# Four rearranged borders in a graph and mixture kernel: hooks ahead of the mixture's first turns, last stores and last statistics per block, column counts on VectorE

## The chip, the cores and the metric

The program runs on one core of one Trainium2 chip. The metric is the device time of one execution in microseconds (us), as the median of several. The engines are named as in the profile: PE is TensorE (PEld its weight loads), DVE is VectorE, ACT is ScalarE, POOL is GpSimd, SP is SyncE, whose queue only issues DMAs here.

## What is computed

6250 nodes of 256 features, 200000 edges for the first layer, 100000 of them for the second. Cut to what matters:

```python
x = x + gnn(layernorm(x))       # agg = segment_sum(x[src], dst); h = agg + x; (h @ W1 + b1) @ W2 + b2
x = x + mixture(layernorm(x))   # 8 experts, all used: three 256x256 layers each, weighted by a softmax gate
x = x + attention(layernorm(x)) # 4 heads, softmax over each node's incoming edges
x = x + top2_ffn(layernorm(x))  # routing by the mean over all nodes, 2 of 8 experts, layernorm after
```

## The kernel before

The nodes lie in NB = 49 blocks of 128. The program is a row of stages, each in its own block with a barrier of all engines at its border: `load_and_sort` (to about 515 us), `first_neighbours` (to 857), `mixture` (to 2957), `attend` (to 5089), then `route` and `experts`.

**Preparation.** `load_and_sort` sorts the edges and builds columns of 128 edges each for the first neighbour sum. Late in it, it counts how many columns start before each block: DVE compares 13 x 50 values per partition (`earlier`, line 754, shown as `prep_keys`), PE sums them over the partitions and over the 13 with 26 matmuls against a column of ones (line 465, into `first_ps`), and DVE works on with the result (`first_last`, line 757). The gathers of keys, and with them everything that follows, wait for what comes out of it.

**The neighbour sum.** POOL gathers 1660 columns of rows: one indirect DMA each (line 1056) fetches 128 node rows, as three bf16 parts of 256, into one of RING = 15 places (`near_rows`). PE adds two columns by six matmuls (line 1072, `sum_rows`) with a mask that DVE has made (line 1089), and DVE adds the result to the accumulator of its block (line 1117). One such pair of columns is a *hook*. PE's sums alternate between two PSUM buffers, so a hook's sum waits for the add of the hook two before. POOL may be 15 columns ahead of PE and then waits on `near.summed`. The first 250 columns are done in `first_neighbours`, where POOL already issues 15 more. The rest is spread over the mixture.

**The mixture** goes by NSB = 7 super blocks of SB = 7 blocks. Ahead of the first one stands a prologue for super block 0, which is: turn (transpose) of the accumulators `h` (`gin_turn` 0 to 3, line 1429), product with the folded GNN weights (`gin` 0 to 6, line 1437), added by DVE to x (lines 1794 and 1720), normalisation (`BN_STATS` line 1728, `BN_AGGR` line 1732, line 1744), turn of the normalised rows (`gate_turn` 0 to 3), gate logits (2), first layer of the first expert (4 wide products, line 1466). Inside a super block come eight experts, then the same steps for the next super block, then the projections of this one for the attention stage. SP loads x (line 1309), h (line 1328) and the weights (line 1337); it stores the projections (lines 1351 and 1352) and x (line 1358).

What sets the order of hooks among these steps is a plan: each step has a weight in `WORK`, and before each step `hooks.upto(...)` emits hooks until their number is the plan's share of the weights so far. PE and DVE run the same plan. FIRST_PLAN covers the prologue with FIRST_HOOKS = 25 hooks; the super blocks have 120 each, the last that has any has 80.

At a super block's end DVE adds expert 7's results for the seven blocks (`add_expert`, line 1830), then takes seven statistics, then the aggregates (`norm_stats`). After the last super block SP waits for all 14 copies of ACT, then loads each block's number into a register and stores its two tiles. POOL makes one all-reduce near that end (line 1410).

```python
WORK = {"layer": 14, "sum": 10, "turn": 8, "gin": 5, "bias_turn": 10, "bias": 7, "logits": 15, "project": 12}
...
            self.upto[name] = hooks * at // total
...
FIRST_PLAN = Plan(gin_spots() + gate_spots() + first_spots(), FIRST_HOOKS)
```

## Time and profile before

| | |
|---|---|
| median of 3 runs | 5442.79 us (5441.46 to 5448.63) |
| the profiled execution | 5456.97 us |
| its span, first to last instruction | 5455.1 us |
| mean granted TensorE clock | 0.812 of full speed |
| busy: PE, DVE, ACT, POOL | 3850.0, 3535.6, 2262.7, 3314.1 us (71, 65, 41, 61%) |
| mean DMA traffic | 144 GB/s |

All rows below are of the one profiled execution, with times from its span's start. Busy time doesn't count waiting, nor the engines' register, branch and semaphore instructions; a matmul's end is modelled. In a timeline, several alike instructions that follow each other stand in one row with their count (x7), and the brackets give the engine's idle time just before and what ended it. A wait for several things is put down to the last. "issue" is idle time in which nothing that the profile shows was awaited.

### The profile page before, as it was taken

To read this page: it belongs to the slowest core of one execution; us is meant where nothing else is said; L and a number is where in the kernel's file an instruction comes from. 1 tells how busy PE (TensorE), PEld (TensorE's weight loads), DVE (VectorE), ACT (ScalarE), POOL (GpSimd) and SP (SyncE) were. 2 spreads that over 40 slices of the span, in tenths; PEclk is the share of its full clock that TensorE was granted. 3 is DMA by queue.
4 is the path that set the end of the run, shared out by engine and by line. 5 is a ranking of instruction groups with operands and counts; after the bars stand their busy time and mean duration, and the time that the engine had idled before them with its cause. 6 is when DMAs were issued, how large, how long until landed. Compare 5 with 4: busy or idle time off the path is not lost. (4 is left out here: it accounts for less than half of the span.)

```text
span 5455.1 us, 102075 instructions
## 1 busy us (share of the span) xinstructions
PE 3850.0 (71%) x20301; PEld 3136.6 (57%) x20302; DVE 3535.6 (65%) x11020; ACT 2262.7 (41%) x6958; POOL 3314.1 (61%) x3372
## 2 busy tenths in 40 slices
PE   0113665788887887879886777777776777777598
PEld 0112224566676666657675666666665666666498
DVE  8996334565565555656555677777777777777576
ACT  2210002334343342424353455565555555555354
POOL 0212776777777777777602777777777777777100
PEclk9555557989999899989898787787777777777799
DMA  2102555666666666666612777777676767666100
GB/s 79 41 31 60 156 157 157 181 181 188 190 185 189 177 197 179 189 193 182 165 46 86 181 185 163 161 165 161 163 163 162 163 164 161 163 163 163 43 21 27
DMA packets 550796, 788.20 MB, mean 144 GB/s; under 512 B 199620, under 2 KB 416043, under 8 KB 550375
## 3 DMA queue, kind: packets, MB, share of 16 engines
q0 software_dynamic: 186624, 552.67, 38.1%
q1 hardware_dynamic: 363876, 232.08, 16.6%
q8 instruction: 124, 2.03, 0.2%
q14 instruction: 172, 1.41, 0.1%
HBM read 739.22 MB, written 38.76 MB: 143 GB/s over the span
## 5 line engine op out<-in xcount | busy, mean ns | idle before, releaser
L1056 POOL DMA_INDIRECT near_rows<-xn_dram,first_nodes x1660 | 1639.6, 988 | 551.7 <-issue 370.8
L2095 POOL DMA_INDIRECT att_gathered<-rows_dram,att_cols x1664 | 1595.8, 959 | 524.1 <-issue 408.0
L2318 PE MATMUL att_sums_ps<-att_gathered,att_is_dst 128*128 128x260 f32 x3328 | 1219.6, 501 | 357.8 <-issue 147.9
L2318 PEld LDWEIGHTS att_sums_ps<-att_gathered,att_is_dst 128*128 128x128 f32 x3328 | 732.8, 244 | 476.8 <-issue 205.9
L2271 ACT ACTIVATE att_gathered<-att_gathered 128x64 f32<-128x64 f32 x3328 | 871.9, 332 | 0.0
L2307 PEld LDWEIGHTS att_node_ps<-keep_node,att_to_edge 128*128 128x128 f32 x3328 | 634.6, 239 | 329.9 <-issue 249.6
L1072 PE MATMUL mix_near_ps<-near_rows,near_is_src 128*128 128x256 bf16 x4230 | 658.9, 284 | 229.7 <-DMA near_rows<-xn_dram,first_nodes 157.8
L2307 PE MATMUL att_node_ps<-keep_node,att_to_edge 128*128 x3328 | 527.5, 268 | 224.9 <-DVE att_to_edge L2120 224.8
L1621 ACT ACTIVATE mix_hidden<-mix_wide,w_bn 128x448 f32<-128x448 f32 x448 | 324.5, 724 | 817.5 <-PE mix_wide L1466 814.4
L1117 DVE TENSOR_TENSOR first_acc<-mix_near_ps,first_acc 128x256 f32 x705 | 297.5, 422 | 532.5 <-PE mix_near_ps L1072 479.7
L1072 PEld LDWEIGHTS mix_near_ps<-near_rows,near_is_src 128*128 128x128 bf16 x4230 | 360.6, 101 | 458.7 <-issue 234.4
L2263 ACT ACTIVATE att_node_ps<-att_scores 128x4 f32<-128x4 f32 x832 | 146.3, 176 | 909.8 <-DVE att_scores L2142 881.5
L2125 DVE TENSOR_SCALAR att_is_dst<-keep_lane,keep_block_base,att_cols 128x128 f32<-128x128 f32 x1664 | 504.9, 355 | 0.0
L2120 DVE TENSOR_SCALAR att_to_edge<-att_rows,keep_node_id 128x256 f32<-128x256 int32 x832 | 301.3, 362 | 283.3 <-issue 277.6
L2158 DVE TENSOR_TENSOR keep_acc<-att_sums_ps,keep_acc 128x260 f32 x832 | 351.1, 422 | 153.3 <-PE att_sums_ps L2318 150.1
L1749 DVE TENSOR_TENSOR mix_h_low<-mix_hidden,mix_h_high 128x448 fp32r<-128x448 f32 x448 | 278.5, 622 | 147.6 <-ACT mix_h_high L1626 141.9
L2149 DVE TENSOR_TENSOR att_gathered<-att_gathered,att_node_ps 128x256 f32<-128x256 f32 x832 | 339.7, 408 | 40.9 <-ACT att_node_ps L2263 40.6
L1089 DVE TENSOR_TENSOR near_is_src<-keep_lane,first_local 128x256 bf16<-128x256 bf16 x830 | 346.8, 418 | 5.8 <-PEq L134 3.3
L437 PE MATMUL prep_turn_ps<-keep_ident,prep_keys 128*128 128x128 f32 x286 | 65.4, 417 | 342.4 <-DVE prep_keys L622 323.9
L1626 ACT CAST mix_h_high<-mix_hidden 128x448 fp32r<-128x448 f32 x448 | 253.8, 567 | 53.9 <-ACT mix_hidden L1621 4.3
L1072 PE MATMUL near_sums_ps<-near_rows,near_is_src 128*128 128x256 bf16 x750 | 187.5, 390 | 122.7 <-DMA near_rows<-xn_dram,first_nodes 67.9
L1466 PE MATMUL mix_sums<-mix_weights_high,mix_h_high 128*128 128x256 f32 x784 | 248.3, 317 | 28.7 <-DVE mix_x_now L1830 28.4
(349 smaller groups left out, 6780.2 us busy)
## 6 DMA issues: line engine op xcount, KB each, us to landing
att_rows<-dst_list SPq DMA_DIRECT2D x832, 128.0 KB
mix_weights<-in_L_ffn_W SPq DMA_DIRECT2D x112, 256.0 KB
att_gathered<-rows_dram,att_cols POOLq DMA_INDIRECT x1664, 2.9
near_rows<-xn_dram,first_nodes POOLq DMA_INDIRECT x1660
mix_weights<-in_L_ffn_Wo SPq DMA_DIRECT2D x56, 256.0 KB
att_cols<-pair_list SPq DMA_DIRECT2D x832, 2.0 KB
xn_dram<-prep_parts SPq DMA_DIRECT2D x7, 1344.0 KB, 5.1
rows_dram<-mix_rows SPq DMA_DIRECT2D x49, 132.0 KB
```

The source lines that it names most:

```text
L1056: pool.indirect_dma_start(out=near.rows[:, t % RING, :], out_offset=None, in_=keep.xn_dram[:, :], in_offset=bass.IndirectOffsetOnAxis(ap=k ...
L1072: last = pe.matmul(sums_ps[at // 2 % 2][:, 0:D], near.is_src[:, at % NEAR_MASKS, :], near.rows[:, at % RING, n * D:(n + 1) * D], start=(d ...
L1089: dve.tensor_tensor(near.is_src[:, slot:slot + 2, :], spread(keep.lane16[:, :].rearrange("p (d c) -> p d c", d=1), every), spread(keep.loc ...
L1621: act.activation(hidden[:, m, here], wide[t % 2][:, 0:HALF], ACT.Relu, bias=keep.bn[:, 2 * n + 1, cols + m:cols + m + 1], scale=keep.bn[:, ...
L2095: pool.indirect_dma_start(out=gathered[:, u, g, :], out_offset=None, in_=keep.rows_dram[:, :], in_offset=bass.IndirectOffsetOnAxis(ap=cols ...
L2120: dve.tensor_scalar(to_edge[:, m, :, :], rows[:, m, :].rearrange("p (q g) -> p g q", g=G), keep.node_id[:, blocks[u]], None, ALU.is_equal) ...
L2125: last = dve.tensor_scalar(is_dst[:, m, g, :], keep.lane[:, :], keep.block_base[:, blocks[u]], cols[:, u, g, 1:2].bitcast(F32), ALU.add, A ...
L2149: dve.tensor_tensor(row, row, spread(p_ps[u % TILES].rearrange("p (h o) -> p h o", o=1), [P, HEADS, DO]), ALU.mult).then_inc(lot0_ready, 1)
L2158: dve.tensor_tensor(here, sums_ps[u % TILES][:, 0:ROW].rearrange("p (b d) -> p b d", b=1), here, ALU.add).then_inc(added, 1)
L2271: last = act.activation(row, row, ACT.Copy, scale=gathered[:, at, 1, D + h:D + h + 1])
L2307: last = pe.matmul(node_ps[u % TILES][:, g * 2 * HEADS:(g + 1) * 2 * HEADS], to_edge[:, u % MASKS, g, :], keep.node[:, blocks[u], :].rearr ...
L2318: last = pe.matmul(sums_ps[u % TILES][:, 0:ROW], is_dst[:, u % MASKS, g, :], gathered[:, u % ASLOTS, g, 0:ROW], start=(g == 0), stop=(g == ...
```

## The change

Four places are changed; what is computed is the same.

- **Column counts.** A DVE reduction adds the 13 comparisons per block first (650 values to 50), and PE then needs 2 matmuls instead of 26.
- **Hooks first.** `WORK` gets an entry `begin` of 64, and FIRST_PLAN starts with it, so that hooks stand ahead of the first turn, both on PE and on DVE. SP issues `load_h(0)` ahead of the seven `load_x(0, ...)`.
- **Last stores.** After the last super block SP loads all block numbers at once and waits for each block's two copies before it stores them.
- **Last statistics.** In every super block the statistics of block b-1 are taken right after expert 7's add of block b; the last one and the aggregates follow.

```diff
+        earlier_sum = found[:, 0, 64:64 + NB + 1]
...
                 for n in range(2):
-                    for j in range(COLS // P):
-                        last = pe.matmul(first_ps[:, n:n + 1], earlier[:, j, n:n + NB], keep.ones[:, 0:1],
-                                         start=(j == 0), stop=(j == COLS // P - 1))
+                    last = pe.matmul(first_ps[:, n:n + 1], earlier_sum[:, n:n + NB], keep.ones[:, 0:1], start=True, stop=True)
...
-                dve.tensor_tensor(earlier, spread(top[:, :].rearrange("p (j b) -> p j b", b=1), every),
-                                  spread(bounds[:, :].rearrange("p (j b) -> p j b", j=1), every), ALU.is_lt).then_inc(earlier_ready, 1)
+                then(dve.tensor_tensor(earlier, spread(top[:, :].rearrange("p (j b) -> p j b", b=1), every),
+                                       spread(bounds[:, :].rearrange("p (j b) -> p j b", j=1), every), ALU.is_lt))
+                dve.tensor_reduce(earlier_sum, earlier.rearrange("p j b -> p b j"), AX.X, ALU.add).then_inc(earlier_ready, 1)
...
-WORK = {"layer": 14, "sum": 10, "turn": 8, "gin": 5, "bias_turn": 10, "bias": 7, "logits": 15, "project": 12}
+WORK = {"layer": 14, "sum": 10, "turn": 8, "gin": 5, "bias_turn": 10, "bias": 7, "logits": 15, "project": 12, "begin": 64}
...
-FIRST_PLAN = Plan(gin_spots() + gate_spots() + first_spots(), FIRST_HOOKS)
+FIRST_PLAN = Plan([("begin", ("begin", 0))] + gin_spots() + gate_spots() + first_spots(), FIRST_HOOKS)
...
+                load_h(0)
                 for b in range(SB):
                     load_x(0, b, block_at(b))
-                load_h(0)
...
-                sp.wait_ge(rows_ready, NSB * 2 * SB)
-                for b in range(SB):
-                    store_rows(b, block_at((NSB - 1) * SB + b))
+                for b, at_block in enumerate(blocks_of(NSB - 1)):
+                    sp.wait_ge(rows_ready, (NSB - 1) * 2 * SB + 2 * b + 2)
+                    store_rows(b, at_block)
...
                 hooks = Hooks(Unit(ALONE, FIRST_HOOKS), FIRST_PLAN, sum_pairs)
+                hooks.upto("begin", 0)
...
-                    add_expert(7, i * S, C_E7, hooks)
-                    norm_stats(1, x_now, i * S, C_E7)
+                    for b in range(SB):
+                        add_expert(7, i * S, C_E7, hooks, (b,))
+                        if b:
+                            take_stats(1, x_now, i * S, C_E7, b - 1)
+                    take_stats(1, x_now, i * S, C_E7, SB - 1)
+                    take_aggr(1)
...
                 hooks = Hooks(Unit(ALONE, FIRST_HOOKS), FIRST_PLAN, take_pairs)
+                hooks.upto("begin", 0)
```

`take_stats` and `take_aggr` are the two halves of the former `norm_stats`, which still calls both for the other normalisation.

PE's queue at the mixture's start, before (`mix_near_ps` is the sum of a hook, six matmuls each; `mix_residual` holds h):

```order
29 L1429 MATMUL mix_turn<-keep_ident,mix_residual 128x128 x4
30 L1072 MATMUL mix_near_ps<-near_rows,near_is_src 128x256 x6
31 L1429 MATMUL mix_turn<-keep_ident,mix_residual 128x128 x4
32 L1072 MATMUL mix_near_ps<-near_rows,near_is_src 128x256 x6
33 L1429 MATMUL mix_turn<-keep_ident,mix_residual 128x128 x4
34 L1072 MATMUL mix_near_ps<-near_rows,near_is_src 128x256 x6
35 L1429 MATMUL mix_turn<-keep_ident,mix_residual 128x128 x2
36 L1072 MATMUL mix_near_ps<-near_rows,near_is_src 128x256 x6
```

and after:

```order
29 L1072 MATMUL mix_near_ps<-near_rows,near_is_src 128x256 x36
30 L1429 MATMUL mix_turn<-keep_ident,mix_residual 128x128 x4
31 L1072 MATMUL mix_near_ps<-near_rows,near_is_src 128x256 x6
32 L1429 MATMUL mix_turn<-keep_ident,mix_residual 128x128 x4
33 L1072 MATMUL mix_near_ps<-near_rows,near_is_src 128x256 x6
34 L1429 MATMUL mix_turn<-keep_ident,mix_residual 128x128 x6
35 L1072 MATMUL mix_near_ps<-near_rows,near_is_src 128x256 x6
36 L1437 MATMUL mix_sums<-w_w,mix_at 128x256 x2
```

Six hooks moved ahead of the first turn; between the turns stand two instead of three.

DVE's queue at the same place, before (the first row adds `w_b` to x, row 1203 makes a mask, `first_acc` is a hook's add):

```order
1202 L1794 TENSOR_TENSOR mix_x_next<-mix_x_next,w_b 128x1792
1203 L1089 TENSOR_TENSOR near_is_src<-keep_lane,first_local 128x256
1204 L1103 TENSOR_LOAD first_meet_block
1205 L1117 ISA
1206 L1117 TENSOR_TENSOR first_acc<-mix_near_ps,first_acc 128x256
1207 L1089 TENSOR_TENSOR near_is_src<-keep_lane,first_local 128x256
1208 L1117 ISA
1209 L1117 TENSOR_TENSOR first_acc<-mix_near_ps,first_acc 128x256
```

and after, from the fourth hook's add on:

```order
1215 L1117 TENSOR_TENSOR first_acc<-mix_near_ps,first_acc 128x256
1216 L1089 TENSOR_TENSOR near_is_src<-keep_lane,first_local 128x256
1217 L1117 ISA
1218 L1117 TENSOR_TENSOR first_acc<-mix_near_ps,first_acc 128x256
1219 L1089 TENSOR_TENSOR near_is_src<-keep_lane,first_local 128x256
1220 L1103 TENSOR_LOAD first_meet_block
1221 L1117 ISA
1222 L1117 TENSOR_TENSOR first_acc<-mix_near_ps,first_acc 128x256
1223 L1802 TENSOR_TENSOR mix_x_next<-mix_x_next,w_b 128x1792
1224 L1089 TENSOR_TENSOR near_is_src<-keep_lane,first_local 128x256
1225 L1117 ISA
1226 L1117 TENSOR_TENSOR first_acc<-mix_near_ps,first_acc 128x256
```

The addition to x now comes behind six adds, with those of the later hooks behind it.

DVE's queue at the last super block's end, before:

```order
2658 L1830 SCALAR_TENSOR_TENSOR mix_x_now<-mix_sums,mix_gate,mix_x_now 128x256 x7
2659 L1728 BN_STATS mix_stats<-mix_x_now 128x6 x7
2660 L1732 BN_AGGR mix_aggr<-mix_stats 128x2 x7
2661 L1742 RECIPROCAL mix_rstd<-mix_std 128x7
2662 L1744 TENSOR_SCALAR mix_rows<-mix_x_now,mix_aggr,mix_rstd 128x256 x7
```

and after:

```order
2669 L1838 SCALAR_TENSOR_TENSOR mix_x_now<-mix_sums,mix_gate,mix_x_now 128x256 x2
2670 L1727 BN_STATS mix_stats<-mix_x_now 128x6
2671 L1838 SCALAR_TENSOR_TENSOR mix_x_now<-mix_sums,mix_gate,mix_x_now 128x256
2672 L1727 BN_STATS mix_stats<-mix_x_now 128x6
2673 L1838 SCALAR_TENSOR_TENSOR mix_x_now<-mix_sums,mix_gate,mix_x_now 128x256
2674 L1727 BN_STATS mix_stats<-mix_x_now 128x6
2675 L1838 SCALAR_TENSOR_TENSOR mix_x_now<-mix_sums,mix_gate,mix_x_now 128x256
2676 L1727 BN_STATS mix_stats<-mix_x_now 128x6
2677 L1838 SCALAR_TENSOR_TENSOR mix_x_now<-mix_sums,mix_gate,mix_x_now 128x256
2678 L1727 BN_STATS mix_stats<-mix_x_now 128x6
2679 L1838 SCALAR_TENSOR_TENSOR mix_x_now<-mix_sums,mix_gate,mix_x_now 128x256
2680 L1727 BN_STATS mix_stats<-mix_x_now 128x6 x2
```

Six of the seven statistics now stand between the adds.

## Rows read from the trace of the kernel before

**Rows 1.** The page's costliest groups: count | busy, mean ns | idle, its releaser

```profile
L1056 POOL DMA_INDIRECT near_rows<-xn_dram,first_nodes x1660 | 1639.6, 988 | 551.7 <-issue 370.8
```

**Rows 2.** Busy us of each engine (instructions), granted clock, DMA share, GB/s

```profile
900.00:950.00 50.00, 43.23 (x274) 35.50 (x274) 30.79 (x79) 20.29 (x32) 38.56 (x38) 0.90 0.59 169
1400.00:1450.00 50.00, 40.56 (x252) 31.25 (x251) 29.43 (x67) 22.11 (x36) 38.42 (x39) 0.97 0.67 194
```

**Rows 3.** Waits, 935 to 2700 us: engine, line, awaited: us in all, times, longest

```profile
PE mix_near_ps L1072 <- DMA near_rows<-xn_dram,first_nodes: 157.8, 201, 3.2
...
POOL near_rows L1056 <- PE mix_near_ps L1072: 133.9, 394, 4.6
```

**Rows 4.** Waits, 2457 to 2700 us, PE alone.

```profile
PE mix_near_ps L1072 <- DMA near_rows<-xn_dram,first_nodes: 3.5, 4, 1.2
```

**Rows 5.** Timeline, mixture's start: start us, duration, engine, line, operation [idle, releaser]

```profile
849.77 0.95 POOL L1056 DMA_INDIRECT near_rows<-xn_dram,first_nodes  x1 [0.30 <-issue]
...
857.82 0.06 DVE L1707 MEMSET mix_eps<- 128x1 f32 x1 [22.28 <-PEq L134]
...
858.14 5.93 SPq L1309 DMA_DIRECT2D mix_x_next<-in_x  x7
865.49 4.51 SPq L1328 DMA_DIRECT2D mix_residual<-first_acc  x7
865.93 2.02 DVE L1794 TENSOR_TENSOR mix_x_next<-mix_x_next,w_b 128x1792 f32<-128x1792 f32 x1 [7.92 <-DMA mix_x_next<-in_x]
...
871.58 1.11 PE L1429 MATMUL mix_turn<-keep_ident,mix_residual 128*128 128x128 f32 x4 [36.61 <-DMA mix_residual<-first_acc]
...
872.48 1.49 PE L1072 MATMUL mix_near_ps<-near_rows,near_is_src 128*128 128x256 bf16 x6
...
874.14 0.95 POOL L1056 DMA_INDIRECT near_rows<-xn_dram,first_nodes  x1 [23.43 <-PE mix_near_ps L1072]
...
876.68 0.82 PE L1072 MATMUL mix_near_ps<-near_rows,near_is_src 128*128 128x256 bf16 x6
```

**Rows 6.** Timeline, end of the counting of columns in the preparation.

```profile
469.61 1.89 DVE L748 TENSOR_REDUCE prep_top<-prep_keys 128x13 f32<-128x1664 f32 x1 [2.15 <-ACT prep_keys L417]
...
472.16 0.84 DVE L754 TENSOR_TENSOR prep_keys<-prep_top,prep_bounds 128x650 f32<-128x650 f32 x1
...
473.05 4.50 PE L465 MATMUL prep_first_ps<-keep_ones,prep_keys 128*49 128x1 f32 x52 [4.05 <-DVE prep_keys L754]
```

**Rows 7.** Busy time from 860 to 900 us, line 1056 (gathers) alone.

```profile
860.00:900.00 40.00, 19.78 (x20) 0.71 0.55 163
```

**Rows 8.** The same for line 1072 (the sums of rows on PE).

```profile
860.00:900.00 40.00, 12.29 (x72) 8.36 (x72) 0.71 0.55 163
```

**Rows 9.** Timeline, the mixture's end and the next stage's first instruction.

```profile
2941.48 0.34 SPq L1351 DMA_DIRECT2D rows_dram<-mix_rows  x1
...
2945.25 0.39 POOL L1410 PARTITION_ALL_REDUCE keep_a_bound<-mix_a_top  x1 [246.33 <-DVE keep_node L1843]
...
2946.93 0.36 DVE L1915 TENSOR_TENSOR keep_node<-keep_node,mix_hidden 128x196 f32<-128x196 f32 x1
...
2950.68 0.44 SPq L1352 DMA_DIRECT2D residual_dram<-mix_residual  x1
2956.63 0.29 SPq L2045 DMA_DIRECT2D att_step_edge<-table_dram  x1
```

**Rows 10.** Timeline, end of the attention stage and start of the routing.

```profile
5087.82 0.42 DVE L2252 COPY keep_node_sum<-att_sums_ps 128x256 f32<-128x256 f32 x1 [1.31 <-PE att_sums_ps L2324]
5089.52 0.41 SPq L2368 DMA_DIRECT2D route_wr<-in_L_ffn_Wr  x1
```

**Rows 11.** Timeline, statistics of the last super block.

```profile
2920.57 2.37 DVE L1728 BATCH_NORM_STATS2 mix_stats<-mix_x_now 128x6 f32<-128x256 f32 x7
```

**Rows 12.** Waits, 2915 to 2921 us, the adds ahead of those statistics.

```profile
DVE mix_x_now L1830 <- PE mix_sums L1466: 2.0, 5, 0.7
```

**Rows 13.** Waits, 1800 to 1830 us, a border between two middle super blocks.

```profile
PE mix_turn L1429 <- DMA mix_residual<-first_acc: 6.6, 1, 6.6
```

10 lines of the change are left out of this document (7 added, 3 removed).

## The prediction, made before the changed kernel ran

> **What bounds the kernel now.** I read the page's list of costliest groups first. One line stands out for the first half of the program: GpSimd (POOL) issues 1660 gathers of 128 node rows each [rows 1], 250 of them in the first stage alone and 15 more issued ahead at its end; the rest, 1395, run beside the mixture. A gather takes 0.95 us and the next follows 0.30 us later, so POOL's own pace is one row of 128 per 1.25 us. The second view is busy time by stretches: in the middle of the mixture POOL is busy 38.4 of 50 us, which is just 0.95 out of each 1.25, so it never pauses; PE is busy 40.6 of 50 [rows 2]. The third view is the waits. From 935 to 2700 us PE waits 201 times, 157.8 us in all, for a gathered row. POOL waits 394 times for PE to free a place in the ring of 15 rows, 133.9 us, but 0.30 of each is the gap that is there anyway: 133.9 - 394 x 0.30 = 15.7 us of real stall [rows 3]. So over most of the mixture the stream of gathers is the bound and PE follows it; only from 2457 us on does PE hardly wait for rows (3.5 us in 243) [rows 4], and there it is PE that sets the pace, after it has arrived on the stream's schedule. After that come a last super block on PE, then the attention stage, on which the change does nothing.
>
> The reader should next look at the mixture's first 20 us [rows 5]. POOL had filled the ring in the stage before (last gather 849.77) and now stands idle until 874.14, because no row is summed before 872.48. PE stands idle until 871.58 for `residual` (the load of h), which SyncE (SP) issues behind seven loads of x. That is the hole at which the largest part of the change aims: 874.14 - 857.82 = 16.3 us in which the bounding engine does nothing and 15 landed rows lie ready.
>
> **Part 1, column counts.** VectorE (DVE) compares 650 values in 0.84 us, then PE runs 26 matmuls in 52 passes for 4.50 us, and DVE goes on when they end at 477.55, 4.55 us after it had ended itself [rows 6]. Everything in this stretch is one chain: POOL's gathers of keys wait for its end, so nothing hides it. New: one reduction of 650 values. The nearest row is the reduction of 1664 in 1.89 us, or 0.74 us by the element; by the 650-value comparison it is 0.84 us [rows 6]. Two matmuls of four passes cost 4 x 4.50/52 = 0.35 us, and 0.1 to 0.3 us go to the hand-overs. New gap: 0.8 + 0.35 + 0.25 = 1.4 us. Gain 4.55 - 1.4 = **3.1 us**; ends 2.7 and 3.5.
>
> **Part 2, six hooks first.** The plan's numbers: work 185 becomes 249, so 25 x 64/249 = 6 of the 25 hooks stand ahead of the first turn, and the count at each later spot is 2 to 3 higher at the turns, equal at the end. On PE's side a hook is six matmuls, 1.49 us at half clock, 0.82 us at full [rows 5]. The first can start when the stage does, at 857.9, since rows and the first masks are there. POOL went on 1.66 us after the first sum began (872.48 to 874.14), so it now goes on at about 859.5: **14.6 us earlier**. On DVE the six adds stand ahead of the addition to x, and the sums alternate between two PSUM buffers, so PE and DVE go hand in hand, 6 x 1.5 = 9 us, until about 867.
>
> SP's order also changes: h is issued first, from 858.1 for about 5 us, and would land near 865 (in before it landed 871.58 - 870.00 = 1.6 us after its last issue), at the latest about 868 with gathers beside it. So PE has no wait left after its hooks. The x loads end their issue at about 869.9 and land 1.9 us later (865.93 - 864.07), at 871.8; DVE's addition of 2.02 us then ends at 873.8 [rows 5]. Behind it in DVE's queue are the adds of hooks 7 and later, which PE needs two hooks on, so PE reaches its fourth turn at about 876, at most 1 us sooner than before (there the hook ahead of the fourth turn starts at 876.68). The weights are issued when they were, at about 870. So the chain of the first block itself starts perhaps 1 us earlier; what it gains is the six hooks that no longer stand in its way, 6 x 0.82 to 6 x 1.49 = 4.9 to 8.9 us until the hook budget is used up.
>
> How much of the 14.6 us does the ring let through? From 860 to 900 us of before POOL issued 20 rows and PE summed 72/3 = 24, so the stream stood 15 + 20 - 24 = 11 rows ahead at 900 [rows 7, 8]. Now 14.6/1.25 = 11.7 more rows are wanted by 900, and the plan has 3 hooks, 6 rows, more summed by the last gate turn: 11 + 11.7 - 6 = 16.7, which is 1.7 more than the ring holds, or 2.1 us of stall, less if PE is a little earlier. I take 1.6. What remains, **13.0 us**, is carried on: PE catches up with the stream in the first super block (40 of 50 us busy in mid-block), and from then on waits for rows as before. Ends: 14.6 if the ring never fills; 4.9 if PE's work is the limit instead.
>
> **Part 3, last stores.** In before SP issues 14 stores from 2941.48 to 2951.12, and the next stage starts at 2956.63 [rows 9]. That first store is issued when the last of ScalarE's 14 copies is there. After, each block's two stores go out as its own copies end, and at 2941.5 only the last two are left: issued by 2942.4, landed by about 2944.3. That clears SP by nearly 9 us. But is SP the last? Its last store should have landed at 2951.12 + 1.9 = 2953.0, 3.6 us before the next stage, while at the end of the attention stage the next stage begins 1.28 us after DVE's last instruction (5088.24 to 5089.52) [rows 10]. So something ends about 2.3 us later than SP's stores, and the only engine with an unlisted tail is POOL: at the mixture's start it had ended its last gather at 850.72, DVE and PE had long been done, and yet the stage began only at 857.82, 7.1 us later [rows 5]. Here POOL's all-reduce ends at 2945.64 [rows 9], and this stays. If POOL's tail is what the border waits for, the stores give **0**. With a tail of 7.1 us the border would be at 2952.7 and the gain 3.9; with SP as the sole cause, DVE's end at 2947.29 plus 3.6 is 2950.9, gain 5.7. I take 0, because the 3.6 us don't fit SP as the last, and keep 5.7 as the other end.
>
> The Trainium skill, "Perfetto Trace Analysis", on GPSIMD instructions, says that such a span in a profile is to be taken as unreliable. By that rule the all-reduce's 0.39 us tells little of when POOL is free, and the forecast stands; read at face value, POOL is done at 2945.64 and the sum would be 5.7 us better. The rows on the mixture's start, where POOL's listed work ends 7.1 us early, agree with the page.
>
> **Part 4, last statistics.** Seven statistics take 2.37 us after the last add [rows 11]. Now six of them stand between adds; DVE waited five times there for PE's sums, 2.0 us in all [rows 12], and six statistics of 0.34 us are 2.0 us, so they just fit. One is left after the last add: 2.37 - 0.34 - 0.4 for the tight fit gives **1.6 us** in the last super block, where PE waits for the normalised rows. In the six other borders it gives nothing: there the turns wait for the load of h, 6.6 us at one of them [rows 13], and that load waits for sums and not for statistics.
>
> **The sum.** 3.1 + 13.0 + 0 + 1.6 = 17.7 us. The profiled execution took 5456.97 us (span 5455.1) and would be at 5439.3; the runs shown have a median of 5442.79, 14.2 lower, and so the forecast is 5442.8 - 17.7 = **5425.1 us**. The extra 14 us lie in the profiled execution alone, and no term above is scaled for them.
>
> **Rivals.**
> (a) The stores pay too. For it: SP's last issue is the latest listed instruction of the stage. Against: the 3.6 us. Time: 5425.1 - 3.9 to - 5.7, about 5420.
> (b) PE is the bound at the start. If the first block's chain, and not the stream, sets when the first super block gets going and PE does not catch up, only the six hooks' 4.9 to 8.9 us are won, say 7. For it: POOL's ring would fill by my own count, and PE is busy 43 of 50 us from 900 to 950 [rows 2]. Against: 157.8 us of waits for rows. Time: 5442.8 - 3.1 - 7 - 1.6 = 5431.1.
> (c) The gain is given back. The ring is full at one of the later borders for longer, or the stretch after 2457 us, where PE sets the pace, swallows the lead. Against: PE gets there on the stream's schedule, and the stream is earlier at every border. Time: 5442.8 - 4.7, about 5438, from parts 1 and 4 alone.
> (d) Slower. At each of the six middle borders the statistics now stand in DVE's queue ahead of expert 7's last adds and of the hook adds that release h. If each border is later by all 2.37 us and PE doesn't make it up, that is 14.2 us against 3.1 + 1.6 + 7: 5442.8 + 2.5 = 5445.3, and more where (c) holds too (5452). It decides from the point where the load of h is issued more than about 1.9 us later after expert 7 than now. Against: DVE is idle there while it waits for PE.
> That the plan doesn't move the hooks is excluded by the order of the built program.
>
> **Chances.** A measurement can tell about 0.2%, 10.9 us, from no change. Forecast (13 to 20 us won) 0.50; (a) 0.21; (b) 0.16; (c) 0.08; (d) 0.05. Faster by over 10.9 us: all of the first two and half of (b), 0.79. Within: 0.17. Slower: 0.04. Range: below, 5442.8 - 3.5 - 14.6 - 2.0 - 5.7 = 5417.0, and the median itself moves by 1 or 2 us; above, (b) with its low end, 5442.8 - 2.7 - 4.9 - 1.0 = 5434.2, plus the same. So 5416 to 5437.
>
> **What the profile after should show.** DVE's next step about 1.4 us after the comparison ended, not 4.6. POOL's first gather of the mixture 1.7 us after the stage's first instruction, and POOL's last gather about 16 us earlier in all (3.1 + 13.0). PE's first turn without a wait for `residual`. SP's last store of the mixture about 1 us after ScalarE's last copy, and the next stage still 11 us after the all-reduce. If the last gather comes only 8 to 12 us earlier, (b) holds; if it comes 16 earlier but the end doesn't, (c). If the distance from the all-reduce to the next stage shrinks, (a).

## The result, and the profile after

The changed kernel takes 5437.4 us in the median of 20 runs (5427.4 to 5444.1), the kernel before 5448.2 us (5440.8 to 5452.8, 20 runs). The ratio is 0.9981, 95% interval 0.9976 to 0.9987: 10.3 us faster, with 7.1 to 13.1 us inside the interval. I had forecast 17.7 us less, 5425.1 us, and a range up to 5437; the time lies just above it. The 20 runs of before also have a median 5.4 us above that of the three that I had, so that of the 12.3 us by which I missed, 5.4 are the starting point and about 7 the gain (10.8 us between the two medians, for 17.7). The 0.4 us beyond the range are less than the shift of the base; the gain itself is where the forecast went wrong.

The profiled execution has a span of 5435.6 us, 19.5 less than before. Where the two traces differ (start of a stage from its first row):

| | before | after | difference |
|---|---|---|---|
| DVE goes on after the column counts | 477.58 | 474.94 | -2.64 |
| first row of the mixture | 857.82 | 853.87 | -3.95 |
| POOL's first gather there, from that row | 16.32 | 1.66 | -14.66 |
| first gate turn, from that row | 35.26 | 39.39 | +4.13 |
| gathers issued in the mixture's first 100 us | 65 | 71 | 6 more |
| POOL's last gather | 2697.97 | 2687.57 | -10.40 |
| last copy of the mixture | 2940.61 | 2927.85 | -12.76 |
| first row of the attention stage | 2956.63 | 2943.85 | -12.78 |
| first row of the routing | 5089.52 | 5069.93 | -19.59 |

The last 6.8 us arise in the attention stage, which the change does not touch; its length has been 2122.8 to 2132.9 us in the 14 traces of this study, so they are scatter. So are some us of the mixture itself: two traces of this one changed kernel differ by 7.1 us in how long after its first row the last copy comes (2074.0 and 2066.9). They may be of different chips: the runs of before have a median of 5448.2 us beside the first and 5437.7 beside the second. But two kernels that are alike up to that copy, `c_after` and `e_noreduce_oldstores`, differ by 4.2 us on one chip (2066.9 and 2071.1). What can be read to a fraction of a us is the prologue and the ends, not the middle.

The column counts, timeline of the changed kernel (start us, duration, engine, line, operation, in brackets the idle time before and its releaser), answering to [rows 6]:

```profile
472.24 0.83 DVE L753 TENSOR_TENSOR prep_keys<-prep_top,prep_bounds 128x650 f32<-128x650 f32 x1
473.11 1.24 DVE L755 TENSOR_REDUCE prep_keys<-prep_keys 128x50 f32<-128x650 f32 x1
...
474.40 0.49 PE L465 MATMUL prep_first_ps<-keep_ones,prep_keys 128*49 128x1 f32 x4 [5.32 <-DVE prep_keys L755]
474.94 0.15 DVE L757 TENSOR_SCALAR prep_first_last<-prep_first_ps 49x2 f32<-49x2 f32 x1 [0.59 <-PE prep_first_ps L465]
```

26 matmuls have become two (four records, 0.49 us), and a reduction of 1.24 us has come in.

The mixture's start, the same view, answering to [rows 5]:

```profile
853.87 0.06 DVE L1708 MEMSET mix_eps<- 128x1 f32 x1 [22.30 <-PEq L134]
...
853.91 2.72 PE L1072 MATMUL mix_near_ps<-near_rows,near_is_src 128*128 128x256 bf16 x12 [22.91 <-PEq L134]
...
855.05 4.98 SPq L1328 DMA_DIRECT2D mix_residual<-first_acc  x7
855.53 0.94 POOL L1056 DMA_INDIRECT near_rows<-xn_dram,first_nodes  x1 [8.76 <-PE mix_near_ps L1072]
...
861.42 5.46 SPq L1309 DMA_DIRECT2D mix_x_next<-in_x  x7
...
863.89 0.66 PE L1429 MATMUL mix_turn<-keep_ident,mix_residual 128*128 128x128 f32 x4 [1.47 <-DMA mix_residual<-first_acc]
...
866.93 0.95 SPq L1337 DMA_DIRECT2D mix_weights<-in_L_ffn_W  x2
...
870.51 2.10 DVE L1802 TENSOR_TENSOR mix_x_next<-mix_x_next,w_b 128x1792 f32<-128x1792 f32 x1 [6.41 <-DMA mix_x_next<-in_x]
...
872.83 1.23 ACT L1592 CAST mix_weights_high<-mix_weights 128x512 fp32r<-128x512 f32 x2 [288.16 <-DMA mix_weights<-in_L_ffn_W]
...
873.97 1.28 ACT L1576 COPY mix_at<-mix_turn 128x512 f32<-128x512 f32 x2
...
874.74 1.51 PE L1429 MATMUL mix_turn<-keep_ident,mix_residual 128*128 128x128 f32 x6 [8.44 <-ACTq L1579]
```

```profile
887.06 0.82 PE L1072 MATMUL mix_near_ps<-near_rows,near_is_src 128*128 128x256 bf16 x6
...
888.35 0.94 POOL L1056 DMA_INDIRECT near_rows<-xn_dram,first_nodes  x1 [0.96 <-PE mix_near_ps L1072]
...
893.26 1.97 PE L1429 MATMUL mix_turn<-keep_ident,mix_rows 128*128 128x128 f32 x8 [5.38 <-DVE mix_rows L1752]
...
895.02 1.49 PE L1072 MATMUL mix_near_ps<-near_rows,near_is_src 128*128 128x256 bf16 x6
...
896.66 0.94 POOL L1056 DMA_INDIRECT near_rows<-xn_dram,first_nodes  x1 [6.12 <-PE mix_near_ps L1072]
```

PE sums the first ready rows at once and POOL goes on 1.66 us after the start, as forecast. h is nearly in time: PE's first turn waits 1.47 us for it, 3.9 us after its last issue (860.03 to 863.89). But x, issued until 866.88, reaches DVE at 870.51, 3.6 us later, where it took 1.9 before; the weights, issued until 867.88, reach ACT at 872.83, 5.0 us later, where they took 2.0. ACT's copies of the turns stand behind its casts of the weights, and PE's third turn waits 8.44 us for ACT. The gate turn comes at 893.26. Between 887.9 and 895.0 PE sums no row, and POOL, its ring full, stands still for 6.12 us, after 0.96 us earlier on.

The mixture's end, answering to [rows 9]:

```profile
2927.85 0.38 ACT L1656 COPY mix_residual<-mix_sums 128x260 f32<-128x260 f32 x1 [0.50 <-PE mix_sums L1437]
...
2928.65 0.43 SPq L1352 DMA_DIRECT2D residual_dram<-mix_residual  x1
...
2932.47 0.39 POOL L1410 PARTITION_ALL_REDUCE keep_a_bound<-mix_a_top  x1 [243.96 <-DVE keep_node L1851]
...
2934.16 0.36 DVE L1928 TENSOR_TENSOR keep_node<-keep_node,mix_hidden 128x196 f32<-128x196 f32 x1
2943.85 0.30 SPq L2058 DMA_DIRECT2D att_step_edge<-table_dram  x1
```

SP's last store is issued 0.8 us after the last copy instead of 10.1, and yet the next stage begins 11.38 us after the all-reduce, to the hundredth as in the kernel before (2945.25 to 2956.63).

### The profile page after: what moved, and what is told of

It reads as the page before. It is cut to its first block and busy times, and to the rows that moved or that the text cites. A ratio compares the mean times of both kernels' runs of the same rounds, so it can differ in the third digit from the quotient of the medians.

```text
span 5435.6 us, 101976 instructions
## 1 busy us (share of the span) xinstructions
PE 3831.4 (70%) x20253; PEld 3121.0 (57%) x20254; DVE 3531.5 (65%) x11021; ACT 2262.7 (42%) x6958; POOL 3301.1 (61%) x3372
```

## The experiments

All times are against the kernel before, in runs that alternated on one chip; the profile of each is one execution. There are three groups of four kernels, each group on a chip of its own with 27 to 33 runs of before, whose medians are 5451.7 us (`e_rest`, `e_hooks`, `e_xfirst`, `e_castlater`), 5437.6 (`e_oldstats`, `e_gap`, `e_eight`, `e_noreduce`) and 5437.7 (`c_after`, `v_laststats`, `e_noreduce_oldstores`, `v_best`). So ratios can be set side by side across groups, and times of the mixture's far end only within one.

**Part 2 apart from the rest.** `e_rest` is the changed kernel with `"begin": 0` and the old order of loads; `e_hooks` is the kernel before with part 2 alone.

> The change without its part 2: no hooks ahead of the first turn, and SyncE loads x ahead of h as before. Parts 1, 3 and 4 stay. If the three parts are worth what the two traces show at their places (column counts 2.64 us, last statistics 1.63 us at the place and 1.0 us by the end of the stage, stores nothing), the time is 3.6 to 4.3 us below before, ratio 0.9993. If the stores pay as well, 8 us or more below. If the statistics cost time at the six middle borders (my rival d), this kernel is no faster than before or up to 10 us slower. In the trace: the mixture's first gather comes 16.3 us after the stage's start, as before, and the distance from the all-reduce to the next stage is 11.4 us.

> Before with part 2 alone (six hooks ahead of the first turn, h loaded ahead of x). The trace of after has POOL's first gather 1.66 us after the stage's start instead of 16.3, but then POOL stalled for 6.8 us at a full ring before the first gate turn, so the stream is only about 8 us ahead from there. Theory: 7 to 8 us faster than before, ratio 0.9986, with that stall of about 6 us around 35 us after the stage's start. Rival (the middle borders' statistics take 3 us off in after): here the gain at the last gather would be about 10 us and not fall off between 1100 and 2500 us, since the statistics stand in the old order.

`e_rest`: ratio 1.0001 (0.9992 to 1.0010). `e_hooks`: 0.9988 (0.9979 to 0.9997), 6.5 us faster. The 3.6 to 4.3 us expected of the three small parts lie inside the first interval (up to 4.4 us faster), and so does nothing at all; timing can't tell. Their places can: DVE goes on after the counts at 474.68 in `e_rest`, and the mixture's prologue is as before, with 64 gathers in the first 100 us. `e_hooks` has 70. So part 2 is where the gain is, and it is about half of the 13 us that I gave it. `e_hooks` has the same stall at the full ring as the changed kernel (6.12 us, 42.8 us after the start), as expected; its rival, a gain that does not fall off along the stage, can't be read against a scatter of 4 us. Views: gathers of line 1056 alone in 100 us from the mixture's first row, us busy (count), clock, DMA share, GB/s; before, then after, then `e_rest` and `e_hooks`.

```profile
857.82:957.82 100.00, 64.16 (x65) 0.82 0.57 166
```

```profile
853.87:953.87 100.00, 69.09 (x71) 0.88 0.62 180
```

```profile
855.10:955.10 100.00, 64.19 (x64) 0.82 0.57 166
```

```profile
856.23:956.23 100.00, 70.46 (x70) 0.88 0.61 179
```

A lead of 14.66 us would be 11 or 12 gathers more at 1.25 us each. There are 6: about 8 us are left 100 us in. The mixture's 65th gather says it more finely: it comes 99.9 us after the first row in before and 92.0 in after, 100.0 in `e_rest` and 92.3 in `e_hooks`. At the end, on the one chip of these two, the last gather comes 1842.1 and 1833.4 us after the first row.

**Which step of the prologue's chain is late.** `e_xfirst` loads x ahead of h again:

```diff
-                load_h(0)
                 for b in range(SB):
                     load_x(0, b, block_at(b))
+                load_h(0)
```

`e_castlater` lets ACT copy the turns before it casts the weights:

```diff
+                copy_turns(0, T_H, at, at_ready, 0)
                 for n in range(2):
                     split_weights(n, 0)
-                copy_turns(0, T_H, at, at_ready, 0)
```

> After, with the seven loads of x ahead of h again; the six hooks stay first. Theory A (x landing late holds DVE's queue up, as x landed 8.5 us later after the stage's start than before, and the turns wait for ScalarE's casts of late weights): with x first DVE's addition to x is through by about 12 us after the start instead of 18.8, the turns still wait for h and for the weights, and the first gate turn comes at 36 to 39 us after the start (39.4 in after, 35.3 in before). Time within 2 us of after. Rival B (h must be early, or PE idles and the ring fills sooner): the turns start 5 us later than in after and the whole is 3 to 5 us slower than after.

> After, with ScalarE's two casts of the first weights moved behind its copies of the first turns. In after PE's third turn waited 8.4 us for ScalarE, whose copies stand behind those casts, and the weights landed 19.0 us after the stage's start. Theory A (the prologue's own chain holds the ring full): the copies start about 11 us after the stage's start instead of 20, then the chain waits for x (landed at 16.6 us), gin ends about 3 us earlier, the first gate turn comes at about 36 us instead of 39.4, the stall at the full ring shrinks from 6.8 to about 3 us, and the time is 2 to 4 us below after (13 us below before). Rival (the ring's size and the plan alone decide): the stall stays at 6 us and the time at after's.

`e_xfirst`: 0.9983 (0.9974 to 0.9992). `e_castlater`: 0.9987 (0.9978 to 0.9996). The two intervals overlap each other and that of after, so it is the traces that decide here. Timeline of `e_castlater`, PE's first turns, ACT's first copy, DVE's addition to x and the first gate turn:

```profile
854.90 0.06 DVE L1708 MEMSET mix_eps<- 128x1 f32 x1 [22.26 <-PEq L134]
...
864.96 0.66 PE L1429 MATMUL mix_turn<-keep_ident,mix_residual 128*128 128x128 f32 x4 [0.97 <-DMA mix_residual<-first_acc]
...
865.65 0.59 ACT L1576 COPY mix_at<-mix_turn 128x512 f32<-128x512 f32 x1 [280.82 <-PE mix_turn L1429]
...
867.20 0.82 PE L1429 MATMUL mix_turn<-keep_ident,mix_residual 128*128 128x128 f32 x6
...
871.98 2.03 DVE L1802 TENSOR_TENSOR mix_x_next<-mix_x_next,w_b 128x1792 f32<-128x1792 f32 x1 [6.74 <-DMA mix_x_next<-in_x]
...
893.75 1.97 PE L1429 MATMUL mix_turn<-keep_ident,mix_rows 128*128 128x128 f32 x8 [5.38 <-DVE mix_rows L1752]
```

The copies did come 9.4 us earlier after the stage's start, and the turns with them, and the gate turn did not move: 38.85 us after the start against 39.39. It waited for x, which DVE had only at 871.98. So theory A of `e_castlater` fell: ACT's order held nothing that x did not hold as well, and POOL's stall at the full ring stayed as its rival said (6.11 us, 42.2 us after the start). It is 7 us faster than before, where the theory had 13. With x first the picture turns:

```profile
853.18 0.06 DVE L1708 MEMSET mix_eps<- 128x1 f32 x1 [22.26 <-PEq L134]
...
862.56 2.03 DVE L1802 TENSOR_TENSOR mix_x_next<-mix_x_next,w_b 128x1792 f32<-128x1792 f32 x1 [0.96 <-DMA mix_x_next<-in_x]
...
868.99 1.12 PE L1429 MATMUL mix_turn<-keep_ident,mix_residual 128*128 128x128 f32 x4 [9.06 <-DMA mix_residual<-first_acc]
...
889.94 1.97 PE L1429 MATMUL mix_turn<-keep_ident,mix_rows 128*128 128x128 f32 x8 [5.38 <-DVE mix_rows L1752]
```

x is there after 9.4 us, h after 15.8 (it landed 3.6 us after its last issue, 865.43, not 1.6), and the gate turn comes at 36.76, 2.6 us sooner than in after. 72 gathers in the first 100 us instead of 71, and the 65th after 89.7 us instead of 92.0. So theory A of `e_xfirst` held. The order h before x, which I took for a help, costs about 2 us of the stream's lead, too little for the timing to show.

**Whether the full ring eats the lead.** `e_gap` puts three of the 25 hooks between the last gin product and the first gate turn (and DVE's split of the first weights behind the normalisation):

```diff
-"project": 12, "begin": 64}
+"project": 12, "begin": 70, "gap": 34}
...
                 gin(0, T_H, 0, C_G, 0, 0, hooks)
+                hooks.upto("gap", 0)
```

`e_eight` does eight hooks first instead of six, and loads x ahead of h as `e_xfirst` does:

```diff
-"project": 12, "begin": 64}
+"project": 12, "begin": 88}
```

> After with three more hooks between the last gin product and the first gate turn, where PE waited 5.4 us for normalised rows and no hook stood, so that POOL ran into the full ring (0.66 + 6.12 us before its 15-place ring was freed). The weights are 70 for begin (6 hooks as in after) and 34 for the gap (3 hooks); DVE takes the split of the first weights behind the normalisation. Theory (the ring fills because no hook stands in that gap): the stall falls from 6.9 us to under 1 us, the 330th gather comes 6 to 7 us earlier after the stage's start than in after (93.3 us), and the time is 4 to 6 us below after, about 15 us below before. Rival (the stream's lead is then lost elsewhere, since PE's own work in the prologue is the limit): the 330th gather is earlier but the last gather is where it was in after (1833.7 us after the start), and so is the time.

> After with eight hooks first instead of six, and x loaded ahead of h. With six hooks and x first the first gate turn came 36.8 us after the start, and the stall was 3.5 us. Two more hooks free four more places (5 us of gathers). Theory of the full ring: the stall falls under 1 us, the 330th gather comes at 88 to 89 us after the start. Time 12 to 14 us below before if the stream's lead lasts to the end of the mixture; the same as the six-hook kernel with x first (0.9983 of before) if PE's own work is the limit in the later super blocks.

`e_gap`: 0.9984 (0.9975 to 0.9993). `e_eight`: 0.9978 (0.9968 to 0.9988). Waits of POOL for a free place in the first 80 us or so of the mixture (us in all, times, longest), after, `e_xfirst`, `e_gap`, `e_eight`:

```profile
POOL near_rows L1056 <- PE mix_near_ps L1072: 21.9, 18, 8.8
```

```profile
POOL near_rows L1056 <- PE mix_near_ps L1072: 18.1, 20, 8.8
```

```profile
POOL near_rows L1056 <- PE mix_near_ps L1072: 18.8, 18, 8.8
```

```profile
POOL near_rows L1056 <- PE mix_near_ps L1072: 16.8, 20, 8.8
```

Of each, 8.8 us is the stall across the stage's border and 0.30 us a time is the usual gap. That leaves 21.9 - 8.8 - 17 x 0.30 = 8.0 us in after, 3.6 in `e_xfirst`, 4.9 in `e_gap` and 2.3 in `e_eight`. After is the highest of the seven traces that have its prologue unchanged; they go from 6.4 to 7.9 by the exact rows. And gathers in 100 us, `e_gap` and `e_eight`:

```profile
853.66:953.66 100.00, 72.14 (x71) 0.90 0.60 180
```

```profile
853.89:953.89 100.00, 73.82 (x74) 0.89 0.64 188
```

`e_gap` missed what was expected of it, a stall under 1 us and 6 to 7 us of lead. Three hooks in the gap did take 1.5 to 3 us off the stall, but made the gate turn a us later (40.36), since their masks and adds stand in DVE's queue ahead of the normalised rows, and the stream won nothing by 100 us: single gathers took 5.3 us longer in all than 0.95 us each, against 2.3 in after. Whether the edit or chance did that, one trace doesn't tell. `e_eight` reached the lead expected of it (74 gathers, 9 more than before, about 11 us), though 2.3 us of stall are left and not under 1. But it has two edits: `e_xfirst`, with x first and six hooks, is already down to 3.6 us of stall, so x first gives the larger part and the two further hooks 1.3 us. In the lead it is 2.3 and 1.5 us (the 65th gather after 92.0, 89.7 and 88.2 us). So the ring is what takes the lead away, and most of what fills it is that the gate's hooks come late. In time, 12.0 us faster than before is not told apart from after's 10.3.

**What the end of the stage waits for.** `e_noreduce` takes the all-reduce off POOL: PE turns the 128 x 4 maxima, DVE reduces them, a second matmul spreads the result. `e_noreduce_oldstores` is the same with part 3 undone.

```diff
-                pool.wait_ge(a1_taken, NSB + 1)
-                pool.partition_all_reduce(keep.a2_bound[:, :], a2_top[:, :], P, bass.bass_isa.ReduceOp.max).then_inc(node_ready, 1)
-                pool.wait_ge(node_ready, 1)
...
+                pe.wait_ge(node_ready, 1)
+                pe.transpose(near_ps[0][0:HEADS, 0:P], a2_top[:, :], keep.ident[:, :]).then_inc(node_ready, 1)
+                pe.wait_ge(node_ready, 3)
+                pe.matmul(near_ps[1][:, 0:HEADS], keep.ones[0:HEADS, :], a2_diag[:, :], start=True, stop=True).then_inc(node_ready, 1)
...
+                then(dve.tensor_reduce(a2_all[:, :], near_ps[0][0:HEADS, 0:P], AX.X, ALU.max))
+                then(dve.tensor_scalar(a2_diag[:, :], keep.ident[0:HEADS, 0:HEADS], a2_all[:, 0:1], None, ALU.mult))
...
+                then(dve.tensor_copy(keep.a2_bound[:, :], near_ps[1][:, 0:HEADS]))
```

> After with the only all-reduce on POOL replaced: PE turns the 128x4 maxima, DVE reduces them over 128, and a matmul against ones spreads the four results. POOL then has nothing after its last gather, 250 us before. In both traces the next stage begins 11.38 us after the all-reduce, although SyncE's last store was issued 5.9 us before that in one and 15.2 us before in the other. Theory (POOL's tail behind the all-reduce sets the border): the next stage begins 2 to 5 us after DVE's last instruction instead of 9.3, the time is 4 to 7 us below after, and part 3 now pays. Rival (the border is set by something else, such as the stores' landing or the barrier itself): the distance from DVE's last instruction stays at 9 us and the time at after's.

> The kernel without POOL's all-reduce (maxima by PE and DVE), with part 3 undone: SyncE waits for all 14 copies, then stores block by block. Without POOL's tail DVE's last instruction was followed by the next stage after 2.0 us. Theory (the stores pay only where POOL's tail is gone): SyncE's last store is issued 10 us after the last copy, lands 2 us later, and the next stage begins 13 to 14 us after the last copy instead of 9.9: 3.5 us slower than with part 3, so about 13 us below before instead of 16. Rival (the store order is worth nothing even then): the same border as with part 3, 9.9 us after the last copy.

`e_noreduce`: 0.9970 (0.9960 to 0.9980), 16.3 us faster than before. `e_noreduce_oldstores`: 0.9982 (0.9973 to 0.9991), 9.8 us where 13 were expected. Timelines of the two, last copy, last store, DVE's last instruction, next stage:

```profile
2926.81 0.38 ACT L1658 COPY mix_residual<-mix_sums 128x260 f32<-128x260 f32 x1 [0.50 <-PE mix_sums L1435]
...
2927.61 0.43 SPq L1354 DMA_DIRECT2D residual_dram<-mix_residual  x1
...
2934.32 0.36 DVE L1933 TENSOR_TENSOR keep_node<-keep_node,mix_hidden 128x196 f32<-128x196 f32 x1
2936.68 0.29 SPq L2063 DMA_DIRECT2D att_step_edge<-table_dram  x1
```

```profile
2924.45 0.38 ACT L1658 COPY mix_residual<-mix_sums 128x260 f32<-128x260 f32 x1 [0.50 <-PE mix_sums L1435]
...
2932.29 0.36 DVE L1933 TENSOR_TENSOR keep_node<-keep_node,mix_hidden 128x196 f32<-128x196 f32 x1
...
2934.47 0.45 SPq L1354 DMA_DIRECT2D residual_dram<-mix_residual  x1
2938.22 0.30 SPq L2063 DMA_DIRECT2D att_step_edge<-table_dram  x1
```

From the last copy to the next stage it is 9.87 us in the first, 13.77 in the second, and 16.00 in before and after alike. Without POOL's all-reduce the border follows DVE's last instruction by 2.0 us; with the old stores it follows the end of SP's last issue by 3.3. So it was POOL that kept the border at 16 us, and part 3 was hidden behind it: it is worth 3.9 us, but only in a kernel without that all-reduce.

What takes the time in POOL's tail stands in the traces, though not in the timeline, which leaves sequencer instructions out. At the end of its block POOL's sequencer runs a DRAIN (operation, count, duration in ns, first and last start), before, after and `e_noreduce`:

```profile
L1284 POOLq DRAIN  x1: 8875/8875/8875, 2945.8 to 2945.8; - x1
```

```profile
L1284 POOLq DRAIN  x1: 8875/8875/8875, 2933.1 to 2933.1; - x1
```

```profile
L1286 POOLq DRAIN  x1: 8872/8872/8872, 2700.2 to 2700.2; - x1
```

In all 11 traces with the all-reduce it begins 0.2 us after that instruction and takes 8.88 us; the next stage begins 1.9 us after its end. Without the all-reduce it takes 8.87 us just the same, but starts when POOL has no more gathers to wait for: in `e_noreduce` at 2700.2, 236 us ahead of the border. So the tail is not the all-reduce's own time: it is the end of POOL's block, and the all-reduce holds it back until the maxima are there.

**The last statistics.** `e_oldstats` undoes part 4 in the changed kernel. `v_laststats` keeps it in the last super block alone. `c_after` is the changed kernel once more.

> After with part 4 alone undone: the seven statistics follow expert 7's adds as a group again, at every border. In the traces with the new order the seven adds of a middle border span 7.9 us instead of 7.1, and at the border near 2430 us the load of h lands 12.3 to 13.0 us after the last add instead of 10.2 to 10.6. Theory (part 4 gives back at the middle borders what it wins in the last block): last add of the mixture 1 to 3 us earlier after the stage's start than in after (2054.6), last copy at 2074 as in after (within 1.5), time within 2 us of after. Rival (part 4 is a pure gain of 1.6 us, as forecast): last add at the same place, last copy 1.0 to 1.6 us later, time 1 to 2 us above after. Second rival (it costs in all): 3 us or more below after.

> After, with the statistics between the adds in the last super block alone; the six borders before it have them as a group again. With the new order the seven adds span 7.9 us instead of 7.1 at those borders, and at the fifth the load of h landed 12.1 to 13.9 us after the last add in seven traces, against 10.2 to 10.6 in three of the old order. Theory (part 4 costs 2 to 5 us at the middle borders and wins 1.6 in the last block): the fifth border's turn comes 10.2 to 10.6 us after the last add, the last copy 2 to 5 us earlier after the stage's start than in after, time 2 to 5 us below after. Rival (the borders' loss is made up by PE before the stage ends): last copy and time within 1.5 us of after.

> The changed kernel itself once more, beside the three below on one chip. Expected: ratio 0.9981 to before within 0.0009, as in its 20 runs; last copy of the mixture 2074 us after the stage's start, give or take the 4 us by which traces of nearly equal kernels have differed there; the border to the attention stage 11.4 us after the all-reduce.

`e_oldstats`: 0.9984 (0.9975 to 0.9993). `v_laststats`: 0.9984 (0.9975 to 0.9993). `c_after`: 0.9985 (0.9976 to 0.9994). All three lie on each other and on after's 0.9981; `c_after` with 8 us of gain for after's 10. I had noticed that with the new order the load of h at the fifth border landed 12.1 to 13.9 us after the last add in seven traces, against 10.2 to 10.6 in three of the old order, and took that for a cost of part 4. `c_after` then had 10.9 with the new order and `v_laststats` 12.1 with the old one, and the last copy at 2066.9 and 2067.2 us after the stage's first row. `e_oldstats`, with part 4 undone, had its last copy still sooner (2064.7), which none of its theories foresaw. The theory fell; a pattern in ten traces was chance, or something that part 4 does not steer. In the last super block the gain is there to be seen:

```profile
2908.42 0.48 DVE L1838 SCALAR_TENSOR_TENSOR mix_x_now<-mix_sums,mix_gate,mix_x_now 128x256 f32<-128x256 f32 x1
2908.82 0.74 DVE L1727 BATCH_NORM_STATS2 mix_stats<-mix_x_now 128x6 f32<-128x256 f32 x2
2909.71 0.58 DVE L1740 BATCH_NORM_AGGREGATE mix_aggr<-mix_stats 128x2 f32<-128x6 f32 x7
```

From the last add to the aggregates it is 1.29 us, where it was 2.92 (2920.16 to 2923.08). The last copy then follows the aggregates after 18.14 us instead of 17.53, so 1.0 of the 1.6 us arrives in this pair of traces. From the last add to the last copy it is 20.3, 20.5 and 21.2 us in the three traces with the old order there, and 18.9 to 19.5 in ten of the eleven with the new one (20.3 in `e_gap`).

**A version from what was learnt.** `v_best`: eight hooks first, x ahead of h, part 4 in the last super block alone, no all-reduce on POOL, and the maxima handed to PE before DVE loads its registers.

> After with what the runs so far favour: eight hooks first and x loaded ahead of h, the statistics between the adds in the last super block alone, the maxima by PE and DVE with PE's first step ahead of DVE's register load. By the parts: before minus 13 (eight hooks, x first, counts) minus 6.3 (no all-reduce) minus 1 (the maxima begun sooner) minus 2 to 5 (statistics): 20 to 25 us below before, ratio 0.9955 to 0.9965. If the gains overlap (PE's own work the limit after 2457 us), 16 us as without the all-reduce alone.

0.9959 (0.9946 to 0.9973): 22.3 us faster than before, 5416.7 us in the median of 5 runs beside 5437.7 of before. 74 gathers in the first 100 us, and 9.42 us from the last copy to the next stage. If the gains simply add, about 11 us of lead, 6.6 at the end, 2.6 from the counts and 1 from the statistics make 21.2, close to the measured time; but the rival's 16 us lies inside the interval too (14.7 to 29.4), and in the one trace the last copy comes 2065.6 us after the first row, only 1.3 sooner than in `c_after` on the same chip. That the whole lead arrives at the end is therefore not shown.

## Why the prediction was wrong, point by point

**What bounds the kernel: right.** POOL's stream of gathers sets the mixture's pace. The lead of 8 us at 100 us into the stage is about what came out at its end: last gather 1840.2 us after the first row before and 1833.7 after, and 8.7 us between `e_rest` and `e_hooks`. (`c_after` has 1828.2, on a chip on which before was 10.5 us faster.)

**Column counts: right in kind, 2.64 us for 3.1.** The reduction of 650 values took 1.24 us, not 0.8. My bound from above, 0.84, was no bound, and the gain lies just under my low end of 2.7. The row that I scaled from reads its 1664 values as they lie; the new one reads 13 values 128 apart for each of 50 results, through a view with its axes exchanged. That this stride is why it is slower by the element (1.91 ns against 1.14) was not tried.

**Hooks first: the term that was mis-sized, about 8 us for 13.0.** The first half of the step held: POOL 14.66 us earlier for a forecast of 14.6. What failed is the next step, how much of that the ring lets through: I took 1.6 us of stall, and it was 7.9 (1.45 + 0.66 + 5.82 us beyond the usual gap; the last two at the gate). Two things were wrong in it.

The larger is the chain. I let x land 1.9 us after its last issue and left the weights where they were, because I took both numbers from a moment in which no gather was under way; only for h did I allow for gathers beside it. With the stream started, x landed 3.6 us and the weights 5.0 us after their last issue. I had the fourth turn up to 1 us sooner after the stage's start; it came 2.2 us later, the first addition of a product 3.7 and the gate turn 4.1. The gate's first hook, which frees the ring again, stood here before:

```profile
893.99 1.49 PE L1072 MATMUL mix_near_ps<-near_rows,near_is_src 128*128 128x256 bf16 x6
```

It ended 37.7 us after the stage's start, and 42.6 in after. These 5.0 us are four rows that POOL could not place.

The smaller is the count. I counted the ring's rows at 900 us, the end of my window of the trace of before, where the gate's hooks had brought it down to 11. It is fullest just before them, at 895: 15 + 17 gathers - 2 x 9 hooks = 14. By then one hook more than I reckoned is moved forward (13 are summed in after, 9 before), so 14 + 11.7 - 8 = 17.7 rows for my 16.7. With the four rows of the late hook the ring would need 21.7 places and has 15: 6.7 rows or 8.4 us, an estimate from these rows, for 7.9 measured. So 14.66 - 7.9, and 1.2 us back because single gathers took 2.3 us longer in all than 0.95 each for 3.5 before, make the 7.9 us of lead at the 65th gather. With x first (`e_xfirst`) the gate's first hook ends 2.6 us sooner, and the stall falls from 7.9 to 3.5 us.

I had named a sign: a last gather 8 to 12 us earlier would mean rival (b). It came 10.4 us earlier. (b), with 4.9 to 8.9 us by the six hooks that leave the chain's way, also gave the size rightly (5431.1 from the three runs' median, or 5436.5 from that of all 20, for a measured 5437.4). Of its mechanism one half holds, that the first block's chain and not the stream sets how the first super block starts. The other, that PE doesn't catch up, does not: from 100 to 300 us after the stage's start PE waits 37.2 us for rows in after and 35.1 in before. The ring takes its toll of POOL in the prologue, and from there the stream is the bound again. That (b)'s number fits is thus partly luck. The granted clock of the first 100 us also rose, from 0.82 to 0.88; over the whole mixture it is 0.93 in both.

**Last stores: right.** 0 us forecast, 0.01 measured between last copy and next stage, and for the reason given: the border kept its 11.38 us to the all-reduce, and `e_noreduce` showed that this distance goes with it. I had put POOL's unseen end about 2.3 us behind the landing of SP's stores (2953.0); its DRAIN ends 1.7 us behind that, at 2954.7. My price of 3.9 us took POOL's tail to be 7.1 us, where it is 11.0; that the stores are worth 3.9 once the tail is gone is chance. The rule of the Trainium skill (Perfetto Trace Analysis, on GPSIMD instructions) that such a span is not to be relied on led to the right forecast: read at face value, POOL was done at 2932.86, 11.0 us before the next stage. But it was not this span that misled: 8.88 of the 11.0 us are the DRAIN behind it.

**Last statistics: right in place, 1.0 to 1.6 us for 1.6.** The rival that they cost time at the middle borders has no support: `v_laststats` and `c_after`, on one chip, lie at 5429.7 us both, and `e_oldstats` has the same ratio. With intervals of 5 us to either side, a cost of 2 us would not have shown.

**The numbers.** The chances gave 0.79 to a gain above 10.9 us; the measured one is 10.3, just on that bound's other side, with 7.1 to 13.1 in its interval. The base was 5.4 us low: I allowed the median 1 or 2 us, though the three runs before me spread over 7.2 and the 20 over 12.

## What to carry to other kernels

When a stalled engine is started earlier, follow it to the next place where it stops: ask when the work comes that frees its ring again, count the ring at its fullest moment and not at the end of a convenient window, and load first what the chain to that work waits for (`e_xfirst`). Give transfers issued beside a newly started stream the landing times that the trace shows with that stream running. Before shortening the last listed work of a stage, look at how the distance from each engine's last row to the next stage compares with other borders: the one that is kept when the rest moves is the bound. Then look for sequencer instructions, which a timeline leaves out: here POOL's DRAIN of 8.88 us cost nothing 236 us ahead of the border and 6.1 us behind a late all-reduce of 0.39 us, so giving that last step to other engines was worth more than any of the four parts but one.

## What the runs showed of the hardware that I had not expected

- At the end of POOL's block in the mixture its sequencer ran a DRAIN of 8.87 to 8.88 us in all 14 traces, with an all-reduce just before it (11 of them) or without (3). With it, the next stage began 11.38 us after the all-reduce's start; with the maxima on PE and DVE (3 DVE and 2 PE instructions, 1.8 us from first to last) it began 2.0 us after DVE's last row. Net 6.1 us. What in the block sets these 8.9 us is open; the DRAIN at the end of the attention stage took 5.62 us.
- The last of seven loads of 128 KB by SP landed 1.6 to 1.9 us after its issue when POOL gathered nothing (before, `e_rest`), and 3.1 to 4.7 us after it with a gather each 1.25 us beside them, in the traces in which an engine waited for it.
- A DVE reduction of 650 values, 13 for each result and 128 values apart, took 1.24 us, one of 1664 values in their order 1.89 us.
- Profiles of kernels alike up to that point differed by 4.2 us on one chip inside one stage of 2070 us, two of the same kernel, perhaps on different chips, by 7.1 us, and the untouched attention stage by up to 10 us over 14 profiles.
